# Router of a mixture-of-experts block: squares, transposes and logits moved into the attention stage's tail, expert weights loaded two stages earlier

## The edit

- The gate and up weights get memory that is laid out in the outermost scope; the scan's keys and queries and the front's ring of inputs are views of the same memory. Their sixteen loads are issued in the cell output stage, behind its one small store. `wd` is still loaded by the router stage.
- The attention stage's tail, for each tile: product with `wo`, addition, square with its sum (ScalarE), transposes (TensorE), copy out (ScalarE), logits into one bank for all tiles (TensorE). The transposes take the rows unscaled; `w_router` is scaled by `g2` once, and the factor 1/rms of each row goes onto the logits in one instruction afterwards.
- In the router stage the stored rows carry 1/rms but not `g2` and are made by ScalarE behind the exponential of the probabilities. An exponential on other data stands ahead of it. `g2` goes onto the turned rows in the experts stage, in two copies for each tile instead of one.
- Eight scans over the tiles' totals become one over 80 elements that restarts by a mask.
- The sum `h_all` + `xh_all` moves to the start of the experts stage.

```diff
 def cell_output_stage(...):
             sp.dma_start(last, zero[:]...).then_inc(emptied, 16)
+            for e in range(EXPERTS):
+                for t, src in zip(expert_w, ("wg", "wu")):
+                    sp.dma_start(t[:, e], d[src][e]).then_inc(expert_in, 16)
             sp.wait_ge(emptied, 16)
...
 def attention_stage(...):
+            pe.wait_ge(wr_ready, EC)
+            for i in range(NT + 2):
+                if i < NT:
+                    rows(i)
+                if i >= 2:
+                    logits(i - 2)
+                if 1 <= i <= NT:
+                    turn(i - 1)
...
+            act.activation(first_sqrt[:], hmask[:, 0:1], ACT.Sqrt)
+            act.wait_ge(p_ready, PAIRS)
+            squares = sc[:].rearrange("q s h t -> q s (h t)")
+            for i in range(NT):
+                act.wait_ge(hh_ready, i + 1)
+                act.activation(squares[:, i % 2, 0:E], xh_all[:, i], ACT.Square, accum_out=ss[:, i:i + 1]).then_inc(ss_ready, 1)
+                act.wait_ge(ht_done, i + 1)
+                if i >= 2:
+                    act.wait_ge(l_done, i - 1)
+                act.activation(hT[:, i % 2]..., ps[:, HT[i % 2], 0:E], ACT.Copy).then_inc(ht_out, 1)
...
             cycles(dve, cycle)
+            dve.wait_ge(router_in, 16 * len(later))
+            for e in range(EC):
+                dve.tensor_scalar(wrg[:, e], wr[:, e], g2[:, e:e + 1], None, ALU.mult).then_inc(wr_ready, 1)
             for i in range(NT):
                 dve.wait_ge(wo_done, i + 1)
                 dve.tensor_tensor(xh_all[:, i], ps[:, WO[i % 2], 0:E], xh_all[:, i], ALU.add).then_inc(hh_ready, 1)
-            for i in range(NT):
-                dve.wait_ge(hh_ready, i + 1)
-                dve.tensor_tensor(h_all[:, i], xh_all[:, i], h_all[:, i], ALU.add).then_inc(r_ready, 1)
...
 def router_stage(...):
         def _(sp):
-            for e in range(EXPERTS):
-                for t, src in ((wg, "wg"), (wu, "wu")):
-                    sp.dma_start(t[:, e], d[src][e]).then_inc(w_in, 16)
             sp.dma_start(wd[:], d["wd"]).then_inc(wd_in, 16)
...
         def _(act):
-            for t in range(NT):
-                if t >= 2:
-                    act.wait_ge(ss_ready, t - 1)
-                act.activation(junk[:, t % 2], hh[:, t], ACT.Square, accum_out=ss[:, t:t + 1]).then_inc(ss_ready, 1)
             act.wait_ge(ms_ready, 1)
             act.activation(rm[:], ms[:], ACT.Sqrt).then_inc(rm_ready, 1)
-
-            def out(p, s, first):
-                ...
-            ring(act, out, NT)
+            act.activation(first_exp[:], valid[:], ACT.Exp)
+            act.wait_ge(chain, 3)
+            act.activation(pb[:], lg[:], ACT.Exp).then_inc(e_ready, 1)
+            for t in range(NT):
+                act.activation(xf[:, t], hh[:, t], ACT.Copy, scale=rr[:, t:t + 1]).then_inc(xf_ready, 1)
             for t in range(NT):
                 act.wait_ge(xf_ready, t + 1)
                 act.dma_start(x_rows[t * P:(t + 1) * P], xf[:, t]).then_inc(x_out, 16)
-            act.wait_ge(chain, 2)
-            act.activation(pb[:], lg[:], ACT.Exp).then_inc(e_ready, 1)
...
-            with dve.Fori(0, NT) as p:
-                scaled(p)
-            with dve.Fori(0, NT // 2) as i:
-                for s in range(2):
-                    logits(2 * i + s, s)
+            then(dve.tensor_tensor(lg[:], ps[:, LOGITS, 0:NT * EXPERTS]..., each(rr[:]), ALU.mult))
             then(dve.tensor_reduce(red[:, 0], lg[:], AX.X, ALU.max))
...
-            for e in range(EXPERTS):
-                then(dve.tensor_tensor_scan(inc[:, :, e], ones_row[:], totals[:, :, e], 0.0, ALU.mult, ALU.add))
+            then(dve.tensor_copy(by_expert[:], tile_totals.rearrange("q p e -> q e p")))
+            then(dve.tensor_tensor_scan(until[:]..., restart[:], by_expert[:]..., 0.0, ALU.mult, ALU.add))
...
 def experts_stage(...):
-                act.activation(xT[:, s], ps[:, XT, 0:E], ACT.Copy).then_inc(xt_out, 1)
+                for c in range(EC):
+                    cp = act.activation(xT[:, s, c * P:(c + 1) * P], ps[:, XT, c * P:(c + 1) * P], ACT.Copy, scale=g2[:, c:c + 1])
+                cp.then_inc(xt_out, 1)
...
+            for t in range(NT):
+                dve.tensor_tensor(r[:, t], hh[:, t], r[:, t], ALU.add).then_inc(sum_ready, 1)
+            dve.wait_ge(sum_ready, NT)
...
 def build(...):
+        space = m.sb("keys_queries_or_expert_weights", [P, 2 * EXPERTS * EC * HID])
+        wg, wu = (space[:, EXPERTS * EC * HID * i:EXPERTS * EC * HID * (i + 1)]... for i in range(2))
...
-                kbd = cell.sb("keys_by_group", [P, T, B8, B4, NH_CELL])
-                qbd = cell.sb("queries_by_group", [P, T, B8, B4, NH_CELL])
+                kbd, qbd = (space[:, T * E * i:T * E * (i + 1)]... for i in range(2))
+                x_ring = space[:, 2 * T * E:2 * T * E + RING_X * DC * P]...
```

More of the change, by code:

```diff
@@ L36 @@
 CHUNK_PICKS = 5
+LOGITS = 2
 STEPS = P // IMAGES
@@ L40 @@
 PARTS = 3
+RING_X = 4
 COPIES = 4
@@ L680, in ring, with cell_output_stage @@
             step(2 * i + s, s, False)
-def cell_output_stage(nc, ps, o, o_in, h_all, xh_all, xnT, ident, wo, g1, w_in, y_rows):
+def cell_output_stage(nc, ps, o, o_in, h_all, xh_all, xnT, th, sq, ident, wo, g1, w_in, y_rows, d,
+                      expert_w, expert_in):
     RING = 4
@@ L935, in attention_stage @@
         atT = m.sb("attnT", [P, EC, NT * P])
+        wrg = m.sb("w_router_scaled", [P, EC, EXPERTS])
+        hT = m.sb("hhT_tile", [P, 2, EC, P])
+        first_sqrt = m.sb("first_sqrt", [P, 1])
         emptied = m.sem("emptied")
         (zeroed, x_ready, q_ready, k_ready, v_done, v_out, s_done, sc_ready, mx_ready, sub_ready, p_ready,
-         sum_ready, ri_ready, pt_done, pt_out, pv_done, at_ready, at_done, at_out, wo_done, hh_ready, r_ready) = (m.sem(n) for n in (
+         sum_ready, ri_ready, pt_done, pt_out, pv_done, at_ready, at_done, at_out, wo_done, hh_ready, wr_ready, ht_done, ht_out, l_done, ss_ready) = (m.sem(n) for n in (
             "zeroed", "x_ready", "q_ready", "k_ready", "v_done", "v_out", "s_done", "sc_ready", "mx_ready",
             "sub_ready", "p_ready", "sum_ready", "ri_ready", "pt_done", "pt_out", "pv_done", "at_ready", "at_done",
-            "at_out", "wo_done", "hh_ready", "r_ready"))
+            "at_out", "wo_done", "hh_ready", "wr_ready", "ht_done", "ht_out", "l_done", "ss_ready"))
         block = m.stack.enter_context(nc.Block())
         PT, SC, VB, PV, AT = 0, 2, 4, 5, 6
-        WO = (5, 7)
+        WO, HT = (5, 7), (0, 1)
         def cycles(eng, cycle):
@@ L1039, in _, with rows @@
             pe.wait_ge(at_out, PAIRS)
-            for i in range(NT):
+            def rows(i):
                 if i >= 2:
@@ L1046, in _, with turn, logits @@
                 mm.then_inc(wo_done, 1)
+            def turn(i):
+                pe.wait_ge(hh_ready, i + 1)
+                if i >= 2:
+                    pe.wait_ge(ht_out, i - 1)
+                for e in range(EC):
+                    mm = pe.transpose(ps[:, HT[i % 2], e * P:(e + 1) * P], xh_all[:, i, e * P:(e + 1) * P], ident[:])
+                mm.then_inc(ht_done, 1)
+            def logits(i):
+                pe.wait_ge(ht_out, i + 1)
+                for e in range(EC):
+                    mm = pe.matmul(ps[:, LOGITS, EXPERTS * i:EXPERTS * (i + 1)], hT[:, i % 2, e], wrg[:, e],
+                                   start=(e == 0), stop=(e == EC - 1))
+                mm.then_inc(l_done, 1)
+            pe.wait_ge(wr_ready, EC)
[6 more added lines that the diff above has]
+                    turn(i - 1)
         @block.scalar
@@ L1126, in _, with router_stage @@
                 dve.tensor_tensor(xh_all[:, i], ps[:, WO[i % 2], 0:E], xh_all[:, i], ALU.add).then_inc(hh_ready, 1)
-            for i in range(NT):
-                dve.wait_ge(hh_ready, i + 1)
-                dve.tensor_tensor(h_all[:, i], xh_all[:, i], h_all[:, i], ALU.add).then_inc(r_ready, 1)
-def router_stage(nc, d, ps, hh, const, c_in, wg, wu, wd, w_in, wd_in, w_hi, w_lo,
-                 tile_expert, of_slot, x, x_in, x_rows, ident):
-    with Mem(nc, "router") as m:
[L1141 to L1146, removed]
+def router_stage(nc, d, ps, hh, ss, const, c_in, wd, wd_in, w_hi, w_lo, tile_expert, of_slot, x, x_in, x_rows):
+    with Mem(nc, "router") as m:
+        wr, g2, before, allones, valid, starts, index, spare, place, bounds, pick, own_place, restart = const
+        ms, rm, rr = (m.sb(n, [P, NT]) for n in ("hh_ms", "hh_rms", "hh_rrms"))
+        first_exp = m.sb("first_exp", [P, NT])
+        xf = m.sb("x_rows_scaled", [P, NT, E])
+        (lg, pb, top, best, left, chosen, comb, base, pos, t0, t1, totals) = (
             m.sb(n, [P, NT, EXPERTS]) for n in (
-                "logits", "router_probs", "top8", "top2", "others", "chosen", "combine", "until_tile", "before",
+                "logits", "router_probs", "top8", "top2", "others", "chosen", "combine", "before",
```

(55 more changed lines are left out.)

32 lines of the change are left out of this document (16 added, 16 removed).

## The computation

```python
h = x + _attention(_rmsnorm(x, g1), wq, wk, wv, wo)
y = h + _moe(_rmsnorm(h, g2), w_router, wg, wu, wd)

def _rmsnorm(x, w):
    return x * jax.lax.rsqrt(jnp.mean(x * x, axis=-1, keepdims=True) + EPS) * w

def _moe(x, w_router, wg, wu, wd):
    xf = x.reshape(-1, E)
    probs = jax.nn.softmax(xf @ w_router, axis=-1)
    topw, topi = jax.lax.top_k(probs, TOP_K)
    topw = topw / jnp.sum(topw, axis=-1, keepdims=True)
    combine = jnp.sum(one_hot(topi, NUM_EXPERTS) * topw[..., None], axis=1)
    g = jax.nn.silu(jnp.einsum('td,xdh->txh', xf, wg))
    u = jnp.einsum('td,xdh->txh', xf, wu)
    eo = jnp.einsum('txh,xhd->txd', g * u, wd)
    return jnp.einsum('txd,tx->td', eo, combine)
```

## Where the time went without the edit

| what | before |
|---|---|
| time, median of 3 | 831.32 us (829.9 to 835.07) |
| profiled execution: its own time | 826.59 us |
| profiled execution: span | 824.5 us |
| mean granted TensorE clock | 0.906 of full |
| busy: TensorE / VectorE / ScalarE / GpSimd | 643.9 / 366.4 / 289.8 / 370.5 us |
| HBM read / written | 76.24 / 13.50 MB |

### One profiled run, no edit

One profiled execution on the slowest core, in us unless ns is written; L12 is line 12 of the kernel. 1 busy time (PEld: TensorE's weight loads), 2 busy tenths in 40 slices (PEclk: granted clock), 3 DMA queues, 4 the chain that ended last, 5 costly groups with the idle time before them and its releaser, 6 DMA issues. The chain is left out here.

```text
span 824.5 us, 13329 instructions
## 1 busy us (share of the span) xinstructions
PE 643.9 (78%) x4600; PEld 409.5 (50%) x4601; DVE 366.4 (44%) x759; ACT 289.8 (35%) x603; POOL 370.5 (45%) x350
## 2 busy tenths in 40 slices
PE   5988758777888775669688888440899999999991
PEld 3645423333333332447467767330566676676760
DVE  2577746455655564543367674546111111111114
ACT  1444435454555554640054543310222222222220
POOL 3567559777989886003666660001122222222110
PEclk9999969899999999769899999655899999999996
DMA  8356279999999991000000000596000000000006
GB/s 305 105 149 157 80 173 230 217 216 213 216 221 219 205 212 34 17 1 1 20 1 2 0 0 0 219 441 283 20 30 27 33 21 31 26 32 30 25 1 191
DMA packets 47028, 90.73 MB, mean 110 GB/s; under 512 B 17733, under 2 KB 35302, under 8 KB 41992
## 3 DMA queue, kind: packets, MB, share of 16 engines
q1 hardware_dynamic: 43048, 82.94, 37.5%
q0 software_dynamic: 2496, 5.91, 2.3%
q10 hardware_dynamic: 1440, 1.31, 0.5%
HBM read 76.24 MB, written 13.50 MB: 109 GB/s over the span
## 5 line engine op out<-in xcount | busy, mean ns | idle before, releaser
L557 POOL TENSOR_TENSOR new_state<-beta,state 128x1024 f32<-128x1024 f32 x76 | 178.7, 2364 | 34.6 <-DMA beta<-beta_rows 23.7
L603 DVE TENSOR_TENSOR new_state<-new_state,ps 128x1024 f32<-128x1024 f32 x76 | 92.8, 1221 | 88.1 <-PE ps L635 45.5
L564 ACT ACTIVATE state<-new_state 128x1024 f32<-128x1024 f32 x76 | 80.3, 1057 | 102.4 <-DVE new_state L603 102.4
L1372 POOL DMA_INDIRECT x_tile<-x_rows,token_and_pick_of_slot x26 | 26.8, 1032 | 184.2 <-PE ps L1439 104.9
L1530 DVE TENSOR_TENSOR hidden<-ps,gate 128x352 f32<-128x352 f32 x52 | 27.3, 524 | 143.6 <-ACT gate L1514 143.6
L635 PE MATMUL ps<-delta,keys_turned 32*128 32x256 f32 x608 | 57.4, 445 | 34.8 <-DVE delta L598 34.6
L1474 PE MATMUL ps<-expert_wd,hiddenT 128*128 (+1 forms) x312 | 76.8, 388 | 1.0 <-ACT hiddenT L1507 1.0
L1461 PE MATMUL ps<-expert_wg,xT_tile 128*128 x208 | 71.5, 467 | 0.6 <-ACT xT_tile L1498 0.6
L1461 PE MATMUL ps<-expert_wu,xT_tile 128*128 x208 | 70.7, 463 | 0.0
L1474 PEld LDWEIGHTS ps<-expert_wd,hiddenT 128*128 128x128 f32 (+1 forms) x312 | 55.1, 189 | 15.5 <-issue 9.9
L635 PEld LDWEIGHTS ps<-delta,keys_turned 32*128 32x128 f32 x608 | 27.1, 192 | 71.4 <-issue 70.5
(11 more groups left out here) (215 smaller groups left out, 1091.4 us busy)
## 6 DMA issues: line engine op xcount, KB each, us to landing
beta<-beta_rows SPq DMA_DIRECT2D x38, 1024.0 KB, 15.8
expert_wd<-in_wd SPq DMA_DIRECT2D x1, 6144.0 KB, 35.0
expert_wg<-in_wg SPq DMA_DIRECT2D x8, 704.0 KB
expert_wu<-in_wu SPq DMA_DIRECT2D x8, 704.0 KB
beta_rows<-betas SPq DMA_DIRECT2D x40, 128.0 KB, 2.2
tok_x<-in_xT SPq DMA_DIRECT2D x10, 384.0 KB, 4.8
y_picks<-y_rows SPq DMA_DIRECT2D x10, 256.0 KB, 5.2
v_rows<-v_parts SPq DMA_DIRECT2D x10, 192.0 KB, 2.1
```

Of the source, the lines that this page charges most:

```text
L557: pool.tensor_tensor(Tb[a][:], beta[t % AHEAD][:, HALF * W * a:HALF * W * (a + 1)], S[a][:], ALU.mult).then_inc(t_ready[a], 1)
L564: act.activation(S[a][:], Tb[a][:], ACT.Tanh).then_inc(s_ready[a], 1)
L603: dve.tensor_tensor(tb, tb, ps[:, U:U + HALF, W * a:W * a + W], ALU.subtract).then_inc(a_ready[a], 1)
L1372: pool.indirect_dma_start(x[:, t % 2], None, x_rows, bass.IndirectOffsetOnAxis(ap=of_slot[:, 0, t:t + 1], axis=0), bounds_check=NT * P - 1 ...
```

## On the chip

The edit saved 3.5% of the run time.

| what | before | changed |
|---|---|---|
| median time | 832.29 us (829.9 to 835.07, 4 runs) | 804.1 us (797.72 to 806.88, 4 runs) |
| ratio, with its 95% interval | | 0.9649 (0.9582 to 0.9717) |
| profiled execution: its own time / span | 826.59 / 824.5 us | 797.72 / 795.9 us |
| mean granted TensorE clock | 0.906 | 0.922 |
| busy: TensorE / VectorE / ScalarE / GpSimd | 643.9 / 366.4 / 289.8 / 370.5 us | 636.2 / 359.9 / 300.2 / 370.8 us |

The kernel became 3.5% faster. The same work is done in both; the page's slices (19.9 us each now) show what moved.

The account below looks back on a forecast made before the run. A serial chain between attention and experts was taken to set that stretch's time. Exponential 16.4 us earlier, one scan about 1 and the 4 us row wait gone start the experts 21.5 us earlier: 810 us, 804 to 816.

Parts of the forecast that it names:

- the stretch is a serial chain, with TensorE nearly idle: First product with wo to the experts' first transpose, 67.9 us: a serial chain sets the time; forecast 21.5 us shorter.
- the exponential moves from behind the logits loop and the stores: Attention tail and router: the exponential starts near 531.5 instead of 547.93, 16.4 us earlier.
- the exponential goes ahead of the stores on ScalarE: Router stage: exponential near 531.5, rows leaving ScalarE between 536 and 541; no separate size given.
- one scan for eight saves about 1 us: Router stage, exponential to the slots' cast, 21.0 us before: about 1 us less, slots known near 551.5.
- the slots (the rows' places in the expert tiles) end last and the 4 us of waiting for the stored rows go: Before the first gather: rows land by about 549, slots near 551.5, so the 4.1 us wait goes.
- The down weights: Router stage: the 6.3 MB of wd take 15 us to load, from about 529 to 544.
- the early loads would be free in the cell output stage: Gate and up, 11.5 MB, need 27 us where DMA idles; holding up cell output and rotary would mean about 834 us.
- the second copy of each expert tile hides under TensorE: Experts stage: the added copy of each tile costs no time, as TensorE bounds the experts.
- the scan before by other things; neither changes much: Scan before the stretch and experts after it: bound by other things and by TensorE; neither changes much.

## Afterwards

### Why the prediction was wrong, with its main mechanism right

**The main cause of the outcome.** The kernel went from 832.3 to 804.1 us because the serial stretch between the attention's last rows and the first expert tile became 23 us shorter, 67.9 to 44.9 us in the profiles, and it took both halves of the change. With the gate and up loads moved early but the old chain, the stretch was 3.1 us shorter and the kernel took 826.1 us; with the short chain but the loads left in the router stage it was 4.9 us shorter and the kernel took 820.9 us, since the rows' stores and gathers then had to pass beside the weights: a gather of rows took 12.5 us to land (median of two) instead of 3.0, and the gathered rows ended last. 3.1 and 4.9 make 8.0; the other 15 us appear only when both are there. The remaining 5 to 6 us came from a place where neither half acts, the scan.

**That the stretch is a serial chain, with TensorE nearly idle, and that the exponential moves from behind the logits loop and the stores: right.** The exponential was forecast 16.4 us earlier after the first product with `wo` and came 18.85 earlier. A tile of the new tail takes 1.48 us on TensorE, not 1.6, the last logits end 16.5 us after the first product, not 18.6, and from there to the exponential it is 2.2 us, not 2.5.

**That the exponential goes ahead of the stores on ScalarE: it was counted as part of the sum, and it is worth more than the sum says.** With the ten scaled copies and stores put back ahead of the exponential the kernel took 816.3 us. The last three stores hold ScalarE for 9.1 us, where the kernel before issued all ten in 4.82 us.

**That one scan for eight saves about 1 us: right.** Exponential to cast went from 21.0 to 19.6 us.

**That the slots (the rows' places in the expert tiles) end last and the 4 us of waiting for the stored rows go: nearly right.** The first gather comes 1.4 us after the end of the cast that gives the slots, not 4.1. Where that cast ends last, as with the loads alone moved, the gap is 0.9 us, so here the rows still end last, by about half a microsecond. They were forecast to land 2.5 us ahead of the slots. The down weights landed 18.9 us after their issue, not 15.

**That the early loads would be free in the cell output stage: right.** DMA was busy at 1.02 of its share and 417 GB/s there, and from the stage's start to the attention it took 68.9 us and 71.7 us in two executions with them, 68.9 and 71.7 in kernels without.

**That the second copy of each expert tile hides under TensorE: right in the steady state**, where a tile takes 8.5 us in both kernels. From the first transpose to the end it is 1.2 us longer all the same: the first tile's sixteen products took 8.0 us instead of 6.9, with the granted clock at 0.58 for 9 us instead of 0.72, and its copy, during which TensorE waits, 0.24 us more.

**The step that failed: "the scan before by other things; neither changes much", which put the scan at nothing.** The stretch was forecast 21.5 us shorter and was 23.0; the kernel was 28 to 29 us faster. By the ratio of 0.9649 (0.9582 to 0.9717) that is 802 us on the 831.3 from which the forecast started, below the range of 804 to 816. The miss is small: the median as measured, 804.1, lies at the edge of the range, and when both kernels were run again the ratio was 0.9692, which would be 805.7.

None of the scan's instructions changed, but the change also swapped a 128 x 256 array of constants for one of 128 x 2 and added one of 128 x 80, and with them moved what is laid out behind, in a scan that needs a load of 1 MB of `beta` at each step. With the changed kernel's constants put back to the old size it took 809.0 us against 803.5 on the same chip, and GpSimd waited 29.4 us for `beta` instead of 16.3. It was then 21.0 us faster than the kernel before, and its stretch and its end account for 21.7. So this pair shows that 5.5 us go with the sizes, though with little margin: two of six executions of the faster kernel lie among the five of the slower one, and another kernel with the new sizes waited 22.3 us, nearly as long as the 23.7 of the kernel before. By what mechanism is open.

### What to carry to other kernels

A stretch that ends when the later of two things arrives, here the slots and the rows on their way through DMA engines that weights keep full, has to be shortened on both: each half alone gave 3 to 5 us of 23. So price a two-part change by the later of the two at each step, and expect either part, tried alone, to look like little. And when a bulk load is in the way, look at what else has to pass the DMA engines, not only at the load: the gate and up weights that the first tile needs had been in for 12 us when the gathered rows came.

Put what the chain waits for ahead of stores in an engine's queue: a store's issue cost 0.5 us seven times and 9 us for the last three. And when a change alters the size of anything that is laid out early, another stage may move, here by 5 to 6 us of 830, though none of its instructions did; compare its waits before giving the difference to the part that was edited.

### What the runs showed of the hardware that was not expected

- The scan's waits for `beta` were 14.8 to 22.3 us with the new sizes of the constants and 23.7 to 29.4 us with the old ones, in eight executions of seven kernels with the same scan instructions, at 208 to 209 GB/s between 120 and 320 us in the three that were compared (before, changed, old sizes). The two groups nearly touch, at 22.3 and 23.7. Which place it is that matters was not tried.
- The first two gathers of rows landed 3.0 us after their issue (median of the two) where no weights were loading, and 12.5 us after it while 6 MB of down weights and the last of the gate and up weights were. In all eight profiles the experts' first transpose came 0.57 or 0.58 us after the second gather's landing, although it reads only the first.
- The issue of a store on ScalarE's queue takes 0.35 to 0.58 us and then, for the last three of ten, 9.1 us, while 6.3 MB of weights are being loaded by another queue. With 17.8 MB of weights loading (the short chain alone) the last three took 2.5 us together, and in the kernel before ten took 4.82 us. More traffic did not mean a longer stall, and the runs do not show what sets it.
- The same cell output stage on the same kernel had a granted clock of 0.81 or 0.69 in its first 12 us, and took 68.9 or 71.7 us with the rotary stage. All three profiles with 0.81 have 68.9, the three with 0.69 have 71.6 or 71.7, and the two between (0.74 and 0.72) 70.9 and 71.3.
